# Third pass of a graph kernel with seven dense groups instead of six, one instruction for three weighted one-hot parts, and earlier signals in the relation stage

### What does this kernel compute?

```python
h = jnp.maximum(_layernorm(x), 0.0)
# layer 0: two normalised convolutions, then a weighted sum over the edges
h = relu(graph_conv(h, W1, b1))          # segment_sum((h * out_norm)[src] @ W, dst) * in_norm + b
h = graph_conv(h, W2, b2)
x = x + segment_sum(h[src] * edge_weight1, dst)
# layer 1: 16 relations with their own mean, a root, a time-weighted part
h = jnp.maximum(_layernorm(x), 0.0)
agg = segment_sum(h[src], dst * 16 + edge_type) / max(cnt, 1)
x_rgcn = einsum('nrd,rdo->no', agg, W) + h @ root + bias      # W = comp x basis
x_time = segment_sum(h[src] * w[:, None], dst) / max(deg, 1)  # w from exp(edge_weight), normalised
h = relu(x_rgcn + x_time @ tp_w + tp_b)
x = x + (h - mean) * rsqrt(var + eps) * gamma + beta
```

### Which lines change?

The third pass has seven dense groups, and the chunks of the last group alone are gathered: 90 instead of 196, three per step of four batches, from the sixth step on, in a ring of 15 slots. The three weighted parts of a batch are one VectorE instruction of 1500 elements instead of three of 500, with the parts laid out side by side. The 25 transposes go four to a PSUM bank, with one copy by ScalarE for each four. The source indices of the first block of the relation stage are copied at the end of the third pass. In the block product the counts come before the relations, and TensorE signals after each bank of four relations; VectorE's block result waits bank by bank.

```diff
--- before.py
+++ after.py
@@ -104,14 +104,14 @@
     IXEND = [QLAST[0] + 1, QLAST[1] + 1, QLAST[2] + 1, BLC]
     RING = BLC
 
-    ND = 6
+    ND = 7
     VD = ND * GD
     V0 = VD // P * BLC + min(n for n in range(BLC) if RANGE[n] + RD > VD % P)
     VN = (NT - 1) * BLC + LASTC - V0
     VB = VD // P
-    VRING = 20
+    VRING = 15
     DSTEPS = ND * GB // 4
-    VLAG = 2
+    VLAG = 5
     VSTEPS = DSTEPS - VLAG
     VT = -(-VN // VSTEPS)
     assert V0 + VSTEPS * VT <= RSLOTS and VN >= (VSTEPS - 2) * VT
@@ -153,7 +153,7 @@
         loB, keyB = sb("loB", [P, NW], BF16), sb("keyB", [P, NW], BF16)
         WN = ND * GB * BW
         ew1C = sb("ew1C", [P, WN])
-        w_part = sb("w_part", [P, 3, WN], BF16)
+        w_part = sb("w_part", [P, WN // 2, 3, 2], BF16)
 
         colR = sb("colR", [P, RSLOTS, 4])
         srcC = sb("srcC", [P, RSLOTS], I32)
@@ -307,8 +307,8 @@
 
 
         w_lo = oh_half[:, 0:2 * BW * P].rearrange("p (a g j c) -> p a g j c", a=2, j=P, c=2)
-        w_dh = oh_half[:, 2 * BW * P:2 * BW * (P + 3 * WC)].rearrange("p (a k g j c) -> p a k g j c", a=2, k=3, j=WC, c=2)
-        w_eq = sb("w_eq", [P, 2, WC * BW], BF16).rearrange("p a (g j c) -> p a g j c", j=WC, c=2)
+        w_dh = oh_half[:, 2 * BW * P:2 * BW * (P + 3 * WC)].rearrange("p (a g k j c) -> p a g k j c", a=2, k=3, j=WC, c=2)
+        w_eq = ew1C[:, 0:WC * BW].bitcast(BF16).rearrange("p (a g j c) -> p a g j c", a=2, j=WC, c=2)
 
         h3_words = H3.rearrange("p t f -> p (t f)").bitcast(F32)
         v_ring = h3_words[:, 0:VRING * F].rearrange("p (n f) -> p n f", f=F)
@@ -340,8 +340,8 @@
         s_idx, s_ohr, s_used, s_wind = (sem(n) for n in ("idx", "ohr", "used", "wind"))
         s_weq, s_wpart, s_now, s_rel = sem("weq"), sem("wpart"), sem("now"), sem("rel")
         s_gate, s_gate2, s_gate3 = sem("gate"), sem("gate2"), sem("gate3")
-        s_timd, s_blk, s_fin, s_var, s_rt, s_res, s_out = (
-            sem(n) for n in ("timd", "blk", "fin", "var", "rt", "res", "out"))
+        s_timd, s_blk, s_rels, s_fin, s_var, s_rt, s_res, s_out = (
+            sem(n) for n in ("timd", "blk", "rels", "fin", "var", "rt", "res", "out"))
         v_tab, v_ixs, v_ready, v_eqs, v_ohs, v_used, v_agg = (
             sem(n) for n in ("v_tab", "v_ixs", "v_ready", "v_eqs", "v_ohs", "v_used", "v_agg"))
         v_landed = [sem(f"v_landed{i}") for i in range(VRING // RJ)]
@@ -859,16 +859,16 @@
             def onehots_weighted(b, k):
 
                 c0 = b * (4 * BW) + k * BW
+                g0 = b * (2 * BW) + k * (BW // 2)
                 dve.wait_ge(s_built, b * 4 + (NBATCH + 4 + k - 1))
                 dve.wait_ge(s_oh, b * 4 + (NBATCH + k - 1))
                 v.tensor_tensor(w_eq[:, k % 2], iotas(P, BW // 2, 1, WC), pairs(keyB[:, ds(c0, BW)], WC),
                                 ALU.is_equal).then_inc(s_weq, 1)
                 v.tensor_tensor(w_lo[:, k % 2], iotas(P, BW // 2, 0, P), pairs(loB[:, ds(c0, BW)], P), ALU.is_equal)
                 dve.wait_ge(s_weq, b * 4 + (k + 1))
-                for part in range(3):
-                    last = v.tensor_tensor(w_dh[:, k % 2, part], w_eq[:, k % 2],
-                                           pairs(w_part[:, part, ds(c0, BW)], WC), ALU.mult)
-                last.then_inc(s_oh, 1)
+                shape = [P, BW // 2, 3, WC, 2]
+                v.tensor_tensor(w_dh[:, k % 2], w_eq[:, k % 2].unsqueeze(2).to_broadcast(shape),
+                                w_part[:, ds(g0, BW // 2)].unsqueeze(3).to_broadcast(shape), ALU.mult).then_inc(s_oh, 1)
 
             def general_onehots(n, q):
 
@@ -931,12 +931,13 @@
 
             def weight_parts():
 
+                rest = ew1C.rearrange("p (g c) -> p g c", c=2)
                 for k in range(2):
-                    v.tensor_copy(w_part[:, k, :], ew1C).then_inc(s_wpart, 1)
+                    v.tensor_copy(w_part[:, :, k, :], rest).then_inc(s_wpart, 1)
                     dve.wait_ge(s_wpart, 2 * k + 1)
-                    v.tensor_tensor(ew1C, ew1C, w_part[:, k, :], ALU.subtract).then_inc(s_wpart, 1)
+                    v.tensor_tensor(rest, rest, w_part[:, :, k, :], ALU.subtract).then_inc(s_wpart, 1)
                     dve.wait_ge(s_wpart, 2 * k + 2)
-                v.tensor_copy(w_part[:, 2, :], ew1C).then_inc(v_ready, 1)
+                v.tensor_copy(w_part[:, :, 2, :], rest).then_inc(v_ready, 1)
 
             def first_weighted_onehots():
 
@@ -1081,6 +1082,8 @@
                     v.tensor_tensor(fin[:, 1, :], mixed[:, 0:F], fin[:, 0, :], ALU.add)
                     v.reciprocal(inv[:, 1, :], inv[:, 0, :]).then_inc(s_fin, 1)
                     for r in range(R):
+                        if r % 4 == 0:
+                            dve.wait_ge(s_rels, b * (R // 4) + (r // 4 + 1))
                         there(2 + r)
                         v.scalar_tensor_tensor(fin[:, r % 2, :], bank[4 + r // 4][:, (r % 4) * F:(r % 4 + 1) * F],
                                                inv[:, 1, r:r + 1], fin[:, (r + 1) % 2, :], ALU.mult,
@@ -1326,6 +1329,7 @@
                             first_half(i)
                     if q == 2:
                         take_gathered(NG - ND - 1)
+                        a.copy(idxs, srcC[:, 0:BLC]).then_inc(s_idx, 4)
                 with act.Else():
                     if q == 0:
                         act.wait_ge(s_lnr, 1)
@@ -1351,11 +1355,11 @@
                 if t % TP == TP - 1:
                     last.then_inc(s_relu, 1)
                     first_half(5 + t // TP)
-            for t in range(NT):
-                act.wait_ge(s_htp, t + 1)
-                a.copy(h2T[:, t * P:(t + 1) * P], bank[4 + t % 2][:, 0:P]).then_inc(s_htd, 1)
+            for n, t in enumerate(range(0, NT, 4)):
+                t1 = min(t + 4, NT)
+                act.wait_ge(s_htp, t1)
+                a.copy(h2T[:, t * P:t1 * P], bank[4 + n % 2][:, 0:(t1 - t) * P]).then_inc(s_htd, 1)
             with act.If(fast == 1):
-                a.copy(idxs, srcC[:, 0:BLC]).then_inc(s_idx, 4)
 
                 def root_of(b):
                     act.wait_ge(s_var, b + 1)
@@ -1367,7 +1371,7 @@
                         if QFIRST[q] >= chunks:
                             break
                         if q == 0 and not first:
-                            act.wait_ge(s_blk, b)
+                            act.wait_ge(s_rels, b * (R // 4))
                         end = min(QLAST[q] + 1, chunks)
                         act.wait_ge(s_used, b * BLC + (RING + end))
                         a.copy(aggn[:, :, q * QD:(q + 1) * QD],
@@ -1489,7 +1493,7 @@
                                        start=True, stop=True)
                     else:
                         for part in range(3):
-                            mm = t_.matmul(to, w_lo[:, i % 2, w // 2, :, w % 2], w_dh[:, i % 2, part, w // 2, :, w % 2],
+                            mm = t_.matmul(to, w_lo[:, i % 2, w // 2, :, w % 2], w_dh[:, i % 2, w // 2, part, :, w % 2],
                                            start=(part == 0), stop=(part == 2))
                 mm.then_inc(s_built, 1)
 
@@ -1657,13 +1661,13 @@
             for t in range(NT):
                 if t % TP == 0:
                     pe.wait_ge(s_h, 2 * 5 + t // TP + 1)
-                if t >= 2:
-                    pe.wait_ge(s_htd, t - 1)
-                t_.transpose(bank[4 + t % 2][:, 0:P], H[:, t, :], ident).then_inc(s_htp, 1)
+                if t >= 8 and t % 4 == 0:
+                    pe.wait_ge(s_htd, t // 4 - 1)
+                t_.transpose(bank[4 + t // 4 % 2][:, t % 4 * P:(t % 4 + 1) * P], H[:, t, :], ident).then_inc(s_htp, 1)
 
             with pe.If(fast == 1):
 
-                pe.wait_ge(s_htd, NT)
+                pe.wait_ge(s_htd, -(-NT // 4))
                 pe.wait_ge(s_wr, 1)
                 pe.sem_inc(s_used, RING)
                 pe.sem_inc(s_wind, 2)
@@ -1710,12 +1714,13 @@
                     for k in range(3):
                         t_.matmul(mixed[:, F:2 * F], timeT[:, k, :], tpws, start=(k == 0), stop=(k == 2),
                                   skip_group_check=True)
+                    t_.matmul(mixed[:, 2 * F:2 * F + R], cntT, ident[0:R, 0:R], start=True, stop=True,
+                              skip_group_check=True).then_inc(s_blk, 1)
                     for r in range(R):
-                        t_.matmul(bank[4 + r // 4][:, (r % 4) * F:(r % 4 + 1) * F], aggn[:, r, :], Wr[:, r, :],
-                                  start=True, stop=True, skip_group_check=True)
-                    mm = t_.matmul(mixed[:, 2 * F:2 * F + R], cntT, ident[0:R, 0:R], start=True, stop=True,
-                                   skip_group_check=True)
-                    mm.then_inc(s_blk, 1)
+                        mm = t_.matmul(bank[4 + r // 4][:, (r % 4) * F:(r % 4 + 1) * F], aggn[:, r, :], Wr[:, r, :],
+                                       start=True, stop=True, skip_group_check=True)
+                        if r % 4 == 3:
```

(1 more changed line is left out.)

### What does the profiler show before the change?

How to read it: one execution, slowest core, us unless ns; L and a number is a source line. 1 busy time by engine, 2 the same in 40 slices (tenths; PEclk the granted TensorE clock), 3 DMA queues, 4 the chain that set the end, 5 groups by cost and what they waited for, 6 DMA issues and landing times.

```text
span 1888.3 us, 42881 instructions
## 1 busy us (share of the span) xinstructions
PE 1497.4 (79%) x16186; PEld 1112.0 (59%) x16186; DVE 1184.6 (63%) x3769; ACT 361.6 (19%) x829; POOL 1133.4 (60%) x1087
## 2 busy tenths in 40 slices
PE   3746998996888889568888887888778888878876
PEld 3634665555766768445556665566556666556654
DVE  7989996506898987535545555555554545554554
ACT  7164555001222221410100000000010000000000
POOL 1500000893777775067777777777777777777772
PEclk9976999997699999657778888788887888787887
DMA  4301300321111111123223232222223232232221
GB/s 119 100 1 83 138 2 15 141 78 42 48 48 46 49 48 40 52 68 80 79 79 81 79 81 79 81 78 80 79 79 79 79 80 79 79 80 80 79 79 35
DMA packets 65420, 133.05 MB, mean 70 GB/s; under 512 B 19891, under 2 KB 45478, under 8 KB 64055
## 3 DMA queue, kind: packets, MB, share of 16 engines
q0 software_dynamic: 47280, 99.19, 19.6%
q1 hardware_dynamic: 18052, 32.56, 5.1%
HBM read 114.44 MB, written 17.24 MB: 70 GB/s over the span
## 4 chain that ended last, share of the span: by engine, by line
PE 31%; POOL 26%; DVE 17%; issue 16%; DMA 7%; ACT 2%; DVEq 1%; POOLq 0%; SPq 0%; ACTq 0%
POOL arena L579 18%; PE bank L1694 9%; POOL H L558 7%; PE bank L1515 7%; DMA arena<-table_scratch,arena 5%; DVE oh_words L855 4%; DVE arena L1085 4%; PE bank L1714 3%; PE bank L1697 2%; PE bank L1699 2%; PE bank L1492 2%; PE bank L1519 1%; DVE arena L707 1%; PE bank L1532 1%; DMA H<-table_scratch,H 1%
## 5 line engine op out<-in xcount | busy, mean ns | idle before, releaser
L579 POOL DMA_INDIRECT arena<-table_scratch,arena x831 | 797.2, 959 | 316.5 <-issue 231.5
L1694 PE MATMUL bank<-arena 128*128 128x256 bf16 (+15 forms) x3369 | 593.6, 284 | 49.7 <-DMA arena<-table_scratch,arena 49.2
L1697 PE MATMUL bank<-arena 128*128 128x48 bf16 x2493 | 508.8, 225 | 0.0
L1694 PEld LDWEIGHTS bank<-arena 128*128 128x128 bf16 x3369 | 314.8, 110 | 133.6 <-DMA arena<-table_scratch,arena 61.0
L1060 DVE TENSOR_TENSOR arena<-arena 128x80 bf16<-128x80 bf16 (+1 forms) x342 | 86.7, 295 | 380.3 <-PE bank L1699 377.1
L1697 PEld LDWEIGHTS bank<-arena 128*128 128x128 bf16 x2493 | 278.9, 112 | 1.5 <-issue 0.2
L558 POOL DMA_INDIRECT H<-table_scratch,H x196 | 215.8, 1101 | 64.8 <-issue 53.9
L1515 PE MATMUL bank<-arena,H 128*128 128x400 bf16 x1200 | 235.6, 338 | 3.1 <-DVE H L392 3.1
L1373 ACT COPY arena<-bank 128x512 f32<-128x512 f32 x98 | 59.0, 602 | 877.5 <-PE bank L1699 877.5
L1064 DVE TENSOR_SCALAR arena<-iota_h,arena 128x256 bf16<-128x256 int16 x831 | 180.5, 296 | 0.0
L1699 PE MATMUL bank<-arena 128*16 128x16 bf16 x831 | 157.1, 189 | 0.0
(11 more groups left out here) (248 smaller groups left out, 1900.2 us busy)
## 6 DMA issues: line engine op xcount, KB each, us to landing
arena<-table_scratch,arena POOLq DMA_INDIRECT x831
spill_scratch<-arena SPq DMA_DIRECT2D x4, 2500.0 KB, 8.0
arena<-spill_scratch SPq DMA_DIRECT2D x4, 2500.0 KB, 8.9
H<-table_scratch,H POOLq DMA_INDIRECT x196
table_scratch<-H SPq DMA_DIRECT2D x5, 480.0 KB, 2.9
table_scratch<-H SPq DMA_DIRECT2D x1, 1600.0 KB, 7.1
out_dram<-arena SPq DMA_DIRECT2D x24, 64.0 KB
edge_scratch<-arena SPq DMA_DIRECT2D x1, 1160.2 KB
```

What stands on the lines that cost most here:

```text
L579: g.indirect_dma_start(ring[:, n, :], None, table3, bass.IndirectOffsetOnAxis(ap=idxs[:, n:n + 1], axis=0)).then_inc(landed[n // RJ], 16)
L1694: t_.matmul(bank[q % 2][:, (a0 - q * QD) * R:(a1 - q * QD) * R], row, seg[:, (a0 - d0) * R:(a1 - d0) * R], start=False, stop=False, skip_g ...
L1697: t_.matmul(bank[2][:, 0:3 * P].rearrange("p (k d) -> p k d", d=P)[:, :, d0:d0 + RD], row, tim, start=False, stop=False, skip_group_check= ...
```

### How long did it take before?

| what | value |
|---|---|
| median of 3 runs | 1887.73 us (1882.48 to 1890.85) |
| the profiled execution's own time, its span | 1890.28 us, 1888.3 us |
| TensorE, VectorE, GpSimd, ScalarE busy | 79%, 63%, 60%, 19% of the span |
| mean granted TensorE clock | 0.841 |
| third pass | about 446 to 768 us of the span |
| first gather of the relation stage | 808.25 us |
| chain that ended last | PE 31%, POOL 26%, DVE 17%, issue 16%, DMA 7% |

### What was expected?

It took GpSimd, VectorE and TensorE as all nearly full in the third pass, and the gathers as pacing the relation stage. Sum: 1887.7 - 4 - 4 - 5 = 1874.7 us, stated as 1875, range 1858 to 1892.

### What happened to the run time?

Run time went down by 0.92%.

The changed kernel takes 1869.78 us in the median of 4 runs (1867.06 to 1872.08), the one before 1887.26 us in its 4: ratio 0.9908, 95% interval 0.9887 to 0.9929, faster by 17.5 us. The profiled execution took 1868.53 us, with a span of 1866.7 us.

A forecast was written before the change was run, and what follows sets the result against it.

The forecast's parts named there:

- The third pass: Third pass: GpSimd removed as the bound and gaps shrink, VectorE's waiting and the start; 4 us won, 12 either way.
- where 15 was forecast: Third pass, VectorE's busy time: about 280 us for 140 batches, after about 265 us for 120.
- the size of the merged product's gain: Third pass: merged product estimated at 0.93 us, so a VectorE batch drops from about 2.2 to 2.0 us.
- Before the relation stage: Transposes to first gather: four tiles a copy cut round trips, index copy gone from the end; 4 us.
- The relation stage: Relation stage: GpSimd hardly waits and the gathers keep their pace, so only the end gains.
- nearly vanish: Relation stage: TensorE's 112 us of waiting behind the block result nearly vanishes with the signal per bank, off the path.
- The end: End of relation stage: 16 additions, 6.17 us, run along with 4.6 us of products; TensorE arrives slightly earlier; 5 us.
- The other side: Third pass: merged product takes 1.6 us, some 0.4 us more per batch, kernel about 1925 us; chance of slower 0.11.

### Why was the prediction right, and where its steps missed?

The forecast was 1875 us, within 1858 to 1892, with 0.57 for faster by over 0.5%; the time is 1869.78 us. The main cause of the 17.5 us is the sum of three separate parts: with the third pass changed alone the kernel took 1879.09 us, 6.9 us less than before on the same chip, and the transposes with the index copy and the signal per bank of relations brought the rest, about 11 us. The medians don't split these 11 us: with either of the two put back alone the kernel took 0.9925 and 0.9923 of the time before, where the whole change gives 0.9908, a difference of 3 us each that is within the intervals. The traces split them, at 4.7 us before the relation stage and about 4 us at the end.

**The third pass (forecast: 4 us won; measured: 7.0 us in the traces, 6.9 us by that kernel's median).** The mechanism was as forecast: GpSimd stopped being the bound, VectorE got more work, and the gaps shrank by more. VectorE is busy 48.4 us of 50 in the middle of the pass. Over the whole pass its busy time rose by 13.6 us (269.9 to 283.5), where 15 was forecast, and the time in which it waits fell from 59 to 38 us. The lengths of the pass show that neither half of it pays alone (the lead is the number of dense steps ahead of the first gathered chunks; the top left kernel alone has the old layout of the three parts):

| | three products | one merged product |
|---|---|---|
| six dense groups, 196 gathers, lead of two steps | 328.8 us (before) | 347.4 us |
| seven dense groups, 90 gathers, lead of five steps | 341.8 us | 321.8 us (after) |

Merging, with its new layout, costs 18.6 us while the gathers hold the pass, where a gather then takes 1195 ns instead of 1101, and saves 20.0 us once VectorE holds it. The medians agree: with six groups and the merged product the kernel took 1899.42 us, with seven groups and three products 1893.2 us, beside 1890.35 us for the kernel before on the same chip, although both had the other two parts, which are worth about 11 us.

**The step that missed here: the size of the merged product's gain.** The duration of 0.93 us was forecast, and 0.935 us measured. But the forecast let a batch of VectorE drop from about 2.2 to 2.0 us, and at the start of the pass it dropped from 2.05 to 1.92 us. Three durations of 0.41 us overlap: together they take 1.07 us, so merging saves 0.14 us of a batch, not 0.2, and not the 0.30 that the durations give. Over 138 batches 0.14 us is 19.3 us, and 20.0 us were measured when the three products were put back. By these batches the work grows by 23 us (120 at 2.05 us to 140 at 1.92), not by 15. That the total came out so near is in part luck: the one-hots of the gathered chunks, for which the forecast had no term, fell by 5.1 us (17.9 to 12.8). The forecast also had no place for what a VectorE instruction does to GpSimd.

**Not foreseen: GpSimd is kept out at the start.** The longer lead of dense steps was to cover the start of the gathers. But the copy of the first 15 indices took 27.6 us, until VectorE's first pair of small fp32 one-hots, and TensorE waited 3.5 us for the first rows. With such a pair put into the lead it took 5.1 us, and the pass shrank by 3.9 us in the one trace of that kernel. So by this trace the change could have won some 4 us more; the time of its single execution doesn't show it. The Trainium skill, "SBUF — State Buffer", section "SBUF: two separate sides", says that a VectorE instruction with two inputs in SBUF and a GpSimd instruction that reads SBUF need the same ports, that whichever starts first has them for the whole instruction, and that the other is fully blocked. This trace agrees on who blocks whom, but the copy waited through some 42 instructions (27.3 us at 1.92 us for each batch of three), not through one.

**Before the relation stage (forecast 4 us, measured 4.7).** The round trips between TensorE and ScalarE held the first gather, together with the index copy behind them. With both put back it was 38.4 us instead of 33.6 from VectorE's first addition after the third pass to the first gather; with both changed, what comes last before the gather is the write of the table.

**The relation stage (forecast: nothing but the end).** That was right, and it was the step with the most at stake. TensorE's 112.2 us of waiting behind the block result fell to 32.7 us, less far than the "nearly vanish" of the forecast, and the gathers took 1049.1 us before and 1050.5 us after, because 831 gathers at 0.96 us and 0.30 us of issue leave no gap to fill. In all eight profiled kernels this stretch was between 1048.2 and 1052.7 us.

**The end (forecast 5 us, measured 6.9 in the two traces, of which about 4 are the change's).** From the last block product to the end it was 21.0 us before and 15.1 after. But the clock was not the same: the 32 matmuls of the relations took 5.50 us before, at a granted clock of 0.50 from the product's start, and 3.84 us after, at 1.00.

```profile
1869.17 5.50 PE L1714 MATMUL bank<-Wr,arena 128*128 128x128 f32 x32
...
1853.00 3.84 PE L1720 MATMUL bank<-Wr,arena 128*128 128x128 f32 x32
```

Where the clock was 0.50 from the start, it was 21.0 us in both traces with the single signal and 17.2 to 17.3 in three with the signal per bank, 3.7 us less. In two in which the clock fell within the product it was 20.0 us with the single signal and 15.8 with the signal per bank, 4.2 us less. So the forecast's 5 us were some 4. TensorE also reached that product 9.0 us after the last gather instead of 10.0, but this distance is 9.0 to 12.4 us over the eight traces, with no order by the kind of signal. So the rest of the 6.9 us is luck of the two executions. The longest chain is as long as ever: VectorE's 16 additions take 6.38 us (6.17 before).

**The other side.** The merged product could have lost its rate with two broadcast operands and taken 1.6 us; it took 0.935 us, so this way stayed closed. Its price, 1925 us, was too low: where VectorE is the bound, 0.67 us more in each of 138 batches is 92 us on top of the measured time, an estimate of about 1962 us.

### What carries over to other kernels?

Before moving work off an engine, find which engine holds that stage, and change the parts together that swap the bound: here one instruction for three, with the layout that goes with it, cost 19 us under one bound and saved 20 us under the other. Count the time of several short instructions by the distance of their starts, not by the sum of their durations. Where GpSimd has to begin something while VectorE runs two-input instructions without a gap, look at the first GpSimd instruction, and start it before the row or leave VectorE a break.

### What did the runs show of the hardware?

- VectorE's bf16 instructions with two inputs in SBUF, one behind the other, held a GpSimd copy of 15 int32 per partition for 27.6 us; at other times such copies took 0.2 us. With three products instead of one it was 30.3 us, so shorter instructions don't let it in. In all eight traces the first such copy of the pass ended 0.25 to 0.44 us after the start of VectorE's first small fp32 pair.
- A gather that GpSimd issues is held as well. One took 6.73 us with seven groups and three products, and one 4.55 us in the kernel before; they ended 0.5 and 0.8 us after VectorE's row stopped. In the changed kernel the gathers from 481.05 to 486.25 us took 1.37 to 1.61 us beside VectorE's row, and the next four, while VectorE stood still from 486.8 to 491.2 us, 0.94 to 0.95 us:

```profile
484.64 1.61 POOL L558 DMA_INDIRECT H<-table_scratch,H  x1 [0.30 <-issue]
...
487.81 0.94 POOL L558 DMA_INDIRECT H<-table_scratch,H  x1 [0.31 <-issue]
...
491.21 0.42 DVE L865 TENSOR_TENSOR ew1C<-iota,keyB 128x500 bf16<-128x500 bf16 x1 [4.42 <-PE bank L1496]
```

  The mean of the gathers in the pass rose from 1101 to 1381 ns between before and after. The section "Who interferes with whom" of the same page of the Trainium skill reports that such instructions didn't stall a GpSimd DMA, and explains it by inference with the interface that they leave free; these rows speak against this for a gather that reads its indices from SBUF.
- The granted clock in the relation stage is lower where TensorE waits less behind the block result. From 830 to 1830 us it was 0.81, 0.82 and 0.81 in the three traces with the single signal, with TensorE busy 784 to 813 us, and 0.78 in all five with the signal per bank, with TensorE busy 819 to 843 us. Here it costs little: the gathers of the stage took 1048.2 to 1050.5 us in the three and 1049.8 to 1052.7 us in the five.
